# bf16 attention scores that read the upper halves of f32 queries and keys, and new step lists

**Profile.** One profiled execution on the slowest core, in us unless ns is written; L12 is line 12 of the kernel. 1 busy time (PEld: TensorE's weight loads), 2 busy tenths in 40 slices (PEclk: granted clock), 3 DMA queues, 4 the chain that ended last, 5 costly groups with the idle time before them and its releaser, 6 DMA issues.

```text
span 928.4 us, 22662 instructions; the slowest of 8 cores (925.6 to 928.4 us)
## 1 busy us (share of the span) xinstructions
PE 827.9 (89%) x9499; PEld 533.9 (58%) x9508; DVE 594.2 (64%) x1030; ACT 504.4 (54%) x931; POOL 297.8 (32%) x373
## 2 busy tenths in 40 slices
PE   6989896789999999899989999999977899988998
PEld 4364383356666665566556666665665644653387
DVE  5239654587878787878787877777751344437544
ACT  2326123576776768686767676767632163125542
POOL 3007105444444444444445454444400600000000
PEclk9989999899999999999999999999997999999999
DMA  7400000011011101110111021000102300310000
GB/s 202 148 1 0 1 1 6 1 36 36 3 52 36 36 7 48 36 36 25 31 35 36 25 65 36 2 25 25 41 3 86 116 0 0 124 59 1 1 1 7
DMA packets 15139, 33.23 MB, mean 36 GB/s; under 512 B 7005, under 2 KB 10172, under 8 KB 14140
## 3 DMA queue, kind: packets, MB, share of 16 engines
q1 hardware_dynamic: 15036, 31.77, 11.3%
HBM read 31.63 MB, written 0.13 MB: 34 GB/s over the span
## 4 chain that ended last, share of the span: by engine, by line
PE 48%; DVE 23%; ACT 18%; issue 9%; POOL 1%; DMA 0%; DVEq 0%; another core or an unknown queue 0%; ACTq 0%; SPq 0%; POOLq 0%
PE PS L859 6%; DVE ARENA L1051 5%; PE PS L1322 5%; ACT ARENA L915 5%; PE PS L879 4%; PE PS L1317 4%; PE PS L161 4%; ACT ARENA L966 4%; DVE ARENA L1054 4%; ACT ARENA L963 3%; ACT L915 2%; DVE ARENA L979 2%; PE PS L282 2%; PE PS L424 2%; PE PS L129 2%
## 5 line engine op out<-in xcount | busy, mean ns | idle before, releaser
L1108 POOL TENSOR_TENSOR ARENA<-ARENA 128x256 f32<-128x256 f32 x192 | 135.4, 727 | 236.6 <-DVE ARENA L1051 236.6
L859 PE MATMUL PS<-WQKV,ARENA 128*128 128x512 f32 x288 | 150.5, 631 | 18.6 <-ACT ARENA L966 8.3
L1051 DVE TENSOR_TENSOR ARENA<-PS,ARENA 128x1024 f32<-128x1024 f32 x96 | 117.0, 1219 | 24.0 <-ACT ARENA L946 24.0
L145 POOL TENSOR_TENSOR LN_R<-LN_S,NHALF 128x2 f32<-128x2 f32 (+1 forms) x32 | 21.4, 678 | 333.1 <-DVE LN_S L140 333.1
L946 ACT ACTIVATE ARENA<-PS 128x512 f32<-128x512 f32 x96 | 57.4, 598 | 103.9 <-PE PS L859 103.8
L992 DVE RECIPROCAL ARENA<-PS 128x256 f32<-128x256 f32 x48 | 84.2, 1754 | 33.2 <-PE PS L831 33.0
L1115 POOL TENSOR_TENSOR ARENA<-ARENA 128x512 f32<-128x512 f32 x96 | 97.7, 1044 | 14.8 <-ACT ARENA L939 12.7
L915 ACT ACTIVATE ARENA<-PS 64x384 f32<-64x384 f32 x192 | 93.0, 485 | 11.0 <-PE PS L815 6.9
L859 PEld LDWEIGHTS PS<-WQKV,ARENA 128*128 128x128 f32 x288 | 47.8, 191 | 59.1 <-issue 33.9
L1054 DVE TENSOR_REDUCE ARENA<-ARENA 128x8 f32<-128x512 f32 x96 | 64.9, 676 | 0.0
L135 ACT ACTIVATE LN_Q<-PS 128x256 f32<-128x256 f32 (+1 forms) x32 | 11.8, 370 | 89.6 <-PE PS L117 89.3
(11 more groups left out here) (350 smaller groups left out, 1584.3 us busy)
## 6 DMA issues: line engine op xcount, KB each, us to landing
WQKV<-L1F_qkv SPq DMA_DIRECT2D x12, 768.0 KB, 4.4
MOEW<-L2F_w SPq DMA_DIRECT2D x2, 2048.0 KB, 11.4
MOEW<-L3F_w SPq DMA_DIRECT2D x2, 2048.0 KB, 13.2
WO<-L1F_wo SPq DMA_DIRECT2D x6, 512.0 KB, 3.6
W<-L1F_w SPq DMA_DIRECT2D x6, 341.0 KB
MOEW<-L0F_g SPq DMA_DIRECT2D x1, 1024.0 KB, 8.3
MOEW<-L0F_u SPq DMA_DIRECT2D x1, 1024.0 KB, 11.4
MOEW<-L0F_d SPq DMA_DIRECT2D x1, 1024.0 KB, 14.6
```

The costliest lines, as they stand in the source:

```text
L859: pe.matmul(PS[:, proj_bank(p), :], L_SH[:, t * P:(t + 1) * P], W_QKV[:, g, q, :], start=True, stop=True).then_inc(p_proj, 1)
L1051: dve.tensor_tensor(L_T12[p % 2].rearrange("p k (h d) -> p k h d", h=8), raw, both, ALU.mult).then_inc(p_t12, 1)
L1108: ins = pool.tensor_tensor(qk[:, :, v, :], t1[:, :, v, :], t2[:, :, 1 - v, :], ALU.add)
```

**Timings so far.**

| | before |
|---|---|
| median of three runs, us | 930.7 (929.21 to 978.04) |
| the profiled execution's own time, us | 930.25 |
| its span, us | 928.4 |
| TensorE matmul busy | 827.9 us, 89% |
| VectorE busy | 594.2 us, 64% |
| ScalarE busy | 504.4 us, 54% |
| GpSimd busy | 297.8 us, 32% |
| granted TensorE clock, slowest core | 0.976 |

**Reference program.**

```python
def attn_layer(x, Wqkv, qs, ksc, Wo):
    q, k, v = split heads of (x @ Wqkv)           # 16 heads, 64 wide
    q = l2norm(q) * qs;  k = l2norm(k) * ksc
    q = q * cos * scale + rotate_half(q) * sin * scale
    k = k * cos / scale + rotate_half(k) * sin / scale
    return local_attention(q, k, v) @ Wo          # sim = q.k * 8, window mask, softmax, times v

def ffn_layer(x, g, bln, W1, b1, W2, b2):
    a, gate = split(layernorm(x) * g + bln) @ W1 + b1
    return a * gelu(gate) @ W2 + b2

for l in range(6):
    y = y + attn_layer(shift_tokens(y), ...)
    y = y + ffn_layer(shift_tokens(y), ...)
```

**Change tried.** The bf16 tiles L_QB and L_KB are gone. Their names are now views of the f32 tiles L_QT and L_KT: every f32 is seen as two bf16 values, and the upper one is taken, which is the f32 cut to 16 bits. L_KT grows by the WIN columns of zeros that L_KB had ahead of its first key. ScalarE evicts each transpose once, in f32, and the bf16 scores wait for that eviction. The four step lists are replaced.

```diff
@@ -681,9 +681,8 @@
         L_SH = c(TS)
         L_TAB = c(4 * NT * DH).rearrange("p (i t d) -> p i t d", i=4, t=NT)
         L_QT = c(NPAIR * T).rearrange("p (h n) -> p h n", h=NPAIR)
-        L_KT = c(NPAIR * T).rearrange("p (h n) -> p h n", h=NPAIR)
-        L_QB = c(NPAIR * T, BF16).rearrange("p (h n) -> p h n", h=NPAIR)
-        L_KB = c(NPAIR * (WIN + T), BF16).rearrange("p (h n) -> p h n", h=NPAIR)
+        L_KT = c(NPAIR * (WIN + T)).rearrange("p (h n) -> p h n", h=NPAIR)
+        L_QB, L_KB = [x.bitcast(BF16).rearrange("p h (n z) -> p h n z", z=2)[:, :, :, 1] for x in (L_QT, L_KT)]
         L_CX = c(NPAIR * TS).rearrange("p (h n) -> p h n", h=NPAIR)
         L_P = [c(2 * NTS * SPAN).rearrange("p (v n) -> p v n", v=2) for _ in range(4)]
         L_DN = c(TS)
@@ -696,10 +695,10 @@
         L_QK = [c(T) for _ in range(2 * NTS)]
         L_SF, L_XC, L_XG = c(TS), c(TS), c(TS)
         L_H = [c(TS) for _ in range(3)]
-        (p_sh, p_proj, p_sq, p_t12, p_add, p_ss, p_rc, p_rn, p_qk, p_turn, p_tev, p_cast, p_v, p_s, p_max,
+        (p_sh, p_proj, p_sq, p_t12, p_add, p_ss, p_rc, p_rn, p_qk, p_turn, p_tev, p_v, p_s, p_max,
          p_st, p_exp, p_pv, p_rd, p_cx, p_out, p_y, p_sf, p_xg, p_ga, p_gelu, p_h, p_tab, p_pre) = [
             sem("p_" + n) for n in (
-                "sh proj sq t12 add ss rc rn qk turn tev cast v s max "
+                "sh proj sq t12 add ss rc rn qk turn tev v s max "
                 "st exp pv rd cx out y sf xg ga gelu h tab pre").split()]
         M_BANK, PROJ, PSUMS = 2, 4, 7
         PV = PS[:, 6, :].rearrange("p (e n) -> p e n", e=2)
@@ -711,13 +710,13 @@
 
 
         ORDER = {
-            "pe": "1P9 0C0 2P0 2P1 0T2 0T3 2P2 1S0 1S1 2P3 1S2 1S3 0C1 2P4 2P5 1M 1T0 1T1 2P6 2P7 1T2 1T3 1C0 2P8 2P9 "
-                  "1C1 3P0 3P1 2F0 3P2 3P3 2F1 2F2 3P4 2S0 2F3 2S1 3P5 2S2 2S3 2F4 3P6 3P7 2F5 2F6 2M 2T0 2T1 2F7 3P8",
-            "act": "0T0 0T1 1P8 1P9 2P0 2P1 0T2 0T3 2P2 2P3 2R 2P4 2P5 1T0 1T1 2P6 1T2 2P7 1T3 2P8 2P9 3P0 3P1 3P2 3P3 "
-                  "2F1 3P4 3R 3P5 2F3 2F4 3P6 3P7 2F5 2F6",
-            "dve": "2P1 1S0 1S1 2P2 2P3 1S2 1S3 1M 0D1 1D0 1D1 3P0 3P1 2F0 3P2 2F2 3P3 2S0 2F3 2S1 2S2 2S3 2F4 2M 2F5 "
-                  "2F6 2F7 4N 2D0 4P0",
-            "pool": "1P0 1P1 0F2 1P2 1K0 1K1 1K2 1P3 1K3 2P0 2P1 2P2 2P3 2K0 2K1 2K2 2K3",
+            "pe": "3P0 3P1 2F0 3P2 2S0 2F1 3P3 2F2 3P4 2F3 2S1 2S2 3P5 2S3 2F4 2F5 3P6 2F6 2M 2T0 2T1 3P7 2F7 3P8 3P9 "
+                  "2C0 4P0 2T2 4P1 2T3 4P2 3S0 3S1 4P3 2C1 4P4 4P5 3S2 3S3 4P6 3M 3T0 3T1 4P7 3T2 3T3 3C0 4P8 4P9 3C1",
+            "act": "1P8 1P9 2P0 0T2 2P1 0T3 2P2 2P3 2R 2P4 2P5 1T0 1T1 2P6 1T2 2P7 1T3 2P8 2P9 3P0 3P1 3P2 2F1 3P3 3P4 "
+                  "3R 2F3 2F4 3P5 2F5 3P6 2F6 2T0 3P7 2T1",
+            "dve": "1P3 0F3 0S1 0S2 0F4 0S3 0F5 0M 0F6 0F7 2N 0D0 2P0 2P1 2P2 2P3 1S0 1S1 1S2 1S3 1M 0D1 1D0 1D1 3P0 3P1 "
+                  "2F0 2S0 3P2 2F2",
+            "pool": "0P1 0P2 0P3 0K0 0K1 0K2 0K3 1P0 1P1 0F2 1P2 1P3 1K0 1K1 1K2 1K3 2P0",
         }
 
         def through_units(engine, attend, project, feed):
@@ -768,7 +767,7 @@
                         pe.matmul(s[sub(r, QS), v, 0:NTS * QSPAN], IDB[half(v), half(v)], Q_BANDS[half(v), b or r, :],
                                   start=True, stop=False, skip_group_check=True)
                     if n == 0:
-                        pe.wait_ge(p_cast, NJ * (u + 1))
+                        pe.wait_ge(p_tev, NJ * (u + 1))
                     for t in range(NTS):
                         for v, r in ((0, 0), (1, 1), (0, 1), (1, 0)):
                             k0 = q0 + t * P + r * QS
@@ -802,11 +801,11 @@
                         for v, r in ((0, 0), (1, 1), (0, 1), (1, 0)):
                             k0 = q0 + t * P + r * KS
                             n1 = min(KSPAN, q0 + TS - k0)
-                            pe.matmul(s[sub(r, KS), v, t * KSPAN:t * KSPAN + n1], L_KT[half(v), pair, k0:k0 + KS],
+                            pe.matmul(s[sub(r, KS), v, t * KSPAN:t * KSPAN + n1], L_KT[half(v), pair, WIN + k0:WIN + k0 + KS],
                                       L_QT[half(v), pair, k0:k0 + n1], start=False, stop=False, skip_group_check=True)
                     if b:
                         for v in range(2):
-                            pe.matmul(s[P - KS:P, v, NTS * KSPAN - WIN:NTS * KSPAN], L_KT[half(v), pair, q0 - KS:q0],
+                            pe.matmul(s[P - KS:P, v, NTS * KSPAN - WIN:NTS * KSPAN], L_KT[half(v), pair, WIN + q0 - KS:WIN + q0],
                                       L_QT[half(v), pair, q0:q0 + WIN], start=False, stop=False, skip_group_check=True)
 
                     if n == 0:
@@ -951,17 +950,12 @@
                                PS[:, proj_bank(p), :].rearrange("p (h d) -> p h d", d=DH), ACT.Copy).then_inc(p_v, 1)
             j = p - NP
             if 0 <= j < NJ:
-                dst, dst_b = ((L_QT, L_QB), (L_KT, L_KB))[j % 2]
-                t0 = b * TS + j // 2 * P
-                d0 = t0 + (WIN if j % 2 else 0)
+                dst = (L_QT, L_KT)[j % 2]
+                t0 = b * TS + j // 2 * P + (WIN if j % 2 else 0)
                 src = PS[:, proj_bank(j), :].rearrange("p (h n) -> p h n", h=4)
                 act.wait_ge(p_turn, NJ * u + j + 1)
                 if u >= 2:
                     act.wait_ge(p_s, 5 * (u - 1))
-                if j == 0 and u == 0:
-                    act.wait_ge(p_pre, 7)
-                act.activation(dst_b[:, 4 * g:4 * g + 4, d0:d0 + P], src, ACT.Copy).then_inc(p_cast, 1)
-                if u >= 2:
                     act.wait_ge(p_st, 4 * (u - 1))
                 act.activation(dst[:, 4 * g:4 * g + 4, t0:t0 + P], src, ACT.Copy).then_inc(p_tev, 1)
 
@@ -1083,7 +1077,7 @@
                                          op0=ALU.add, op1=ALU.add).then_inc(p_y, 1)
 
         def l1f_pool(pool):
-            pool.memset(L_KB[:, :, 0:WIN], 0.0).then_inc(p_pre, 1)
+            pool.memset(L_KT[:, :, 0:WIN], 0.0).then_inc(p_pre, 1)
             pool.memset(L_NMB, 0.0).then_inc(p_pre, 1)
             pool.memset(L_NM, 0.0).then_inc(p_pre, 1)
             ln2_pool(pool, LN_L1F)
```

**Outcome.** Run time went down by 1.5%.

| | before | after |
|---|---|---|
| median, us | 930.7 | 917.18 (914.71 to 926.12, four runs) |
| ratio after/before, 95% interval | | 0.985 (0.9815 to 0.9886) |
| profiled execution's own time, span, us | 930.25, 928.4 | 917.91, 916.1 |
| median of the eight cores' spans, us | 927.6 | 908.2 |
| ScalarE busy, us | 504.4 | 460.1 |

The ratio compares undisturbed executions alone: it leaves out 978.04 and 975.38 us of the four timed executions of before (the other two took 929.21 and 930.7) and the 926.12 us of after, which came with four cores at a granted clock of 0.949 to 0.963, against 914.7 to 917.9 us of the others.

A forecast was written before the change was run, and what follows sets the result against it. TensorE, the fullest engine at 454 of 500 us busy, was taken as the bound, its idle 46 us nearly the ceiling. A third of that, about 15 us, was taken as won: 930.7 - 15 = 916 us, range 899 to 932.

The forecast's parts named there:

- The ceiling: Second feed-forward block: TensorE, busy 454 of 500 us, idles about 46 us, nearly the most that can be won.
- A third of TensorE's idle time, 15 us: Second feed-forward block: a third of TensorE's 46 us idle is won, about 15 us, by copy removal and closer interleaving.
- TensorE's waits that end on ScalarE are small: In 200 us of the block: 2.4 us at the projection, 3.8 us at score steps, against 10.4 us for VectorE's maxima.
- the 3% of the chain of waits: Copies stand between transposes sharing a bank and before the scores, taking 28 us of the chain of waits.
- Between the last transpose and the scores: In the block, the bf16 copies stand on this path too; no separate size given, 28 us of chain in all.
- Most of ScalarE's time is slack: ScalarE is only 70% busy in the block, so most of the 57.5 us of removed copies is slack.
- Partly by the closer interleaving: New lists interleave projection and scores more closely, giving an unsized part of the 15 us.
- Keeping its rate is the likelier case: The bf16 score matmul reading every second half-word keeps its rate, about 24 us in all, as f32 scores read the same tiles.
- The slow rival: Strided bf16 operands read at half rate: 24 us more matmul time, near 950 us; slower by over 2% had chance 0.08.

**Why the prediction was right in the time and wrong in its parts.**

The main cause of the measured outcome is that ScalarE no longer makes 96 bf16 copies of 599 ns each. With the copies gone and the old step lists kept, the six-layer block took 546.05 us instead of 562.05, 16 of the 19 us by which the full change shortened it, and the kernel's ratio was 0.9828 (0.9792 to 0.9864).

- **The time and the direction: right.** 916 us was forecast, in a range of 899 to 932; 917.18 us was measured, ratio 0.985 (0.9815 to 0.9886). The largest chance was put on a change within 2%, which is what the median shows, and the size was about that forecast, 14.7 us.
- **The ceiling: right as a bound, loosely.** TensorE's idle time in the block was 46 us of 500, and 19 us came out of the block.
- **"A third of TensorE's idle time, 15 us": the term was too small, and had no ground in a row.** The block gave 19.0 us in the first pair of traces and 17.3 us in the second. That the kernel's time fell by only about 14 us in the first sitting is a second thing: the time is that of the slowest of eight cores, and in the profiled execution one core had a granted clock of 0.84 just after the block, where another had 1.00, and took 221.3 us for the rest instead of 214.0. The kernel before shows the same scatter (slowest core 3.35 to 4.8 us over the median core on one chip), so it is chance. The near hit on 916 us owes something to these two cancelling, and that is luck.
- **"TensorE's waits that end on ScalarE are small": the failed step.** The prediction set TensorE's waits of 2.4 us at the projection and 3.8 us at the score steps, in 200 us, beside 10.4 us for VectorE's maxima, and took from this that the copies mattered little directly, so that part of the 15 us was left to the lists. The 3.8 us were waits for exponentials at the score steps, and the copies had no part in them: with the copies removed alone, the waits there did not change at all from 200 to 650 us (22.7 us for maxima, 9.4 us for exponentials, both times). What the copies did hold up was small in each row and not small together: over the same 450 us, matmuls of the projection waited 6.1 us and transposes 1.8 us for the eviction behind a copy, and the sums of the exponentials 1.5 us for exponentials behind a copy. All three were gone without the copies. The stretch from a unit's transposes to the next projection gave 2.30 us a layer, all that a layer gained, and 13.5 us in six layers. The same prediction named the better row, the 3% of the chain of waits (28 us) that the copies held, and did not use it in the sum.
- **"Between the last transpose and the scores": this half of the path was not there.** The score steps waited for the same things and as long with and without the copies. The other half, a copy between a transpose and the next one that needs its bank, is what the trace shows, and the projection needs the bank too.
- **"Most of ScalarE's time is slack": right as a share, and no ground for a small term.** The copies add up to 57.5 us, and as they overlap with their neighbours, removing them took 44.3 us off ScalarE's busy time; 16.0 to 17.3 us came off the block, so more than half was slack, and what was not is as large as the whole gain that was forecast. When as many copies were put back behind the evictions, where they delay no eviction of their own, 10.1 us were lost again; put in ScalarE's idle time ahead of the squares, 7.5 us. The Trainium skill (Perfetto Trace Analysis, "Identifying the Most-Contended Engine") advises to optimize the engine of highest occupancy first, and to judge TensorE's headroom by the share of its peak work (MFU) and its weight loads, not by its matmuls' busy time. ScalarE was at the top by none of the busy times: from 200 to 700 us matmuls were busy 454 us, VectorE 378, ScalarE 348 and weight loads 312, and less work on ScalarE helped all the same. The same page's advice ("Optimization Strategy") to find the gaps of the engine that one optimizes, and what blocks it there, is borne out here for TensorE: the projection's gaps of 0.32 to 0.51 us ended with ScalarE's eviction.
- **"Partly by the closer interleaving": nearly wrong.** The new lists alone, with copies, gave a ratio of 0.9959 (0.9932 to 0.9987) and 0 to 1.7 us of block; without copies they added 3.0 us. If they are worth anything, it is once the copies are gone.
- **"Keeping its rate is the likelier case": right.** The bf16 matmul that reads every second half-word took 202 ns against 203, and TensorE's time for 640 of them was 20.0 us against 19.9. The slow rival, 24 us more matmul time and 950 us, did not occur. The Trainium skill (SBUF — State Buffer, the note on "SBUF cachelines") says that a bf16 stride of up to eight elements is free, since it is the hits within 16 bytes that count; a stride of two here agrees.

What stays open is how the 17.3 us divide under the new lists. The same work behind the eviction and not ahead of it is worth 7.3 us (560.35 us with the real copies, 553.1 with idle ones behind the evictions). The other 10 us go with waits for late exponentials: with the idle copies the sums' matmuls waited 11.0 us for them from 200 to 650 us, and not at all in the changed kernel, but no run took these apart from late squares. Why the new lists gain 3.0 us only without copies is not shown either.

**What to carry to other kernels.**

When two engines hand banks to each other, price work taken off the less busy one by what it sits between, read in the chain of waits and in a side-by-side of one period. If the waits are to price it, add up every row that ends on it over the whole stage: here the one row taken showed 2.4 us in 200 us, three rows together 9.4 us in 450, and the block gave 16. Before counting a reordered step list as a gain, time it alone on the old kernel. On eight cores compare the median core and the length of the changed stage beside the kernel's time, as the slowest core was 3 to 8 us over the median one here, changed or not.

**What the runs showed of the hardware.**

- A bf16 operand read in place as the upper half of f32 words, both as weights (106 ns against 107) and as the moving side (202 against 203 ns), ran as fast as a packed one.
- After the block, cores of one execution differ in the granted clock: 0.84 on one and 1.00 on another over the same 30 us, with 129 and 160 matmuls in equal busy time (24.4 us). The core with 0.84 took 221.3 us for the rest of the kernel, the other 214.0. Which core it hit changed from run to run.
- ScalarE copied 128x512 f32 to bf16 in 599 ns from PSUM and in 624 to 629 ns from SBUF. One behind the other such instructions start 0.47 to 0.50 us apart, so 96 copies of 57.5 us in sum took up 44.3 us of its busy time.
